# The half-empty sixth tiles of both expert branches packed into one accumulator bank

## What was changed

The sixth tile's 64 up units and 64 gate units share the bank `ps_g[1]`: up in rows 0 to 63, gate in rows 64 to 127. For that, the sixth tile of the up weights holds both, and the gate weights shrink to five tiles. The LoRA weights of the sixth tile keep separate tiles with zeros in the other half, so both add into the same bank over all 128 rows. Behind it, the sixth tile's low part is written into rows 64 to 127 of the high part's tile; `down_a` and `w_down` hold their last 64 rows twice; one matmul of 128 rows then takes high and low at once. ScalarE, VectorE and GpSimd work on 64 partitions for that tile.

```diff
@@ loads of the expert weights
-             "wu": [((al, al, slice(0, HID)), d["w_up"])],
-             "wg": [((al, al, slice(0, HID)), d["w_gate2"])],
+            "wu": [((al, al, slice(0, HID)), d["w_up"]),
+                    ((al, al, slice(HID, HP)), d["w_gate2"][:, :, FULL * P:HID])],
+             "wg": [((al, al, al), d["w_gate2"][:, :, 0:FULL * P])],
...
-             "bg": [((al, slice(0, HID)), d["gate_b"])],
+             "bg": [((al, slice(0, FULL * P)), d["gate_b"][:, 0:FULL * P]),
+                    ((al, slice(HID, HP)), d["gate_b"][:, FULL * P:HID])],
@@ by_tiles, for down_a and w_down
+                ((slice(0, LAST), FULL, al), src[FULL * P:HID, :]),
+                ((slice(LAST, 2 * LAST), FULL, al), src[FULL * P:HID, :])]
@@ helpers
+        def valid(h):
+            return slice(0, LAST if h % HT == FULL else P)
+        def gate_of(h):
+            h %= HT
+            return ps_g[h % 2][LAST:2 * LAST, :] if h == FULL else ps_g[h % 2][:]
+        def up_of(h):
+            h %= HT
+            return ps_g[h % 2][0:LAST, :] if h == FULL else ps_u[h % 2][:]
+        def low_of(hi, lo, h):
+            return (hi, slice(LAST, 2 * LAST)) if h % HT == FULL else (lo, slice(0, P))
+        def down_passes(pe, out, hi, lo, w_h, w_l, h, start, stop, swap):
+            terms = [(hi, w_h), (hi, w_l)] if h == FULL else [(hi, w_h), (lo, w_h), (hi, w_l)]
+            for m, (x, w) in enumerate(terms):
+                a, b = (x, w) if swap else (w, x)
+                last = pe.matmul(out, a, b, start=start and m == 0, stop=stop and m == len(terms) - 1)
+            return last
@@ TensorE, output
-                            three_passes(pe, out, mix_h[:, h, tok], mix_l[:, h, tok],
-                                         wd_h[:, h, :], wd_l[:, h, :], h == 0, False)
+                            down_passes(pe, out, mix_h[:, h, tok], mix_l[:, h, tok],
+                                        wd_h[:, h, :], wd_l[:, h, :], h, h == 0, False, True)
@@ TensorE, step
+                    if h == FULL:
+                        at_least(pe, p1_done, c - 1)
+                        for kt in range(KT):
+                            three_passes(pe, ps_g[j][:], wu_h[:, kt, hid], wu_l[:, kt, hid],
+                                         x2h[k][:, kt, :], x2l[k][:, kt, :], kt == 0, False)
+                        pe.wait_ge(aml_done, 4 * n + 2)
+                        for b_h, b_l, a in ((bu_h, bu_l, 0), (bg_h, bg_l, 1)):
+                            last = three_passes(pe, ps_g[j][:], b_h[:, hid], b_l[:, hid],
+                                                am_h[k][:, a, :], am_l[k][:, a, :], False, a == 1)
...
-                    for out, b_h, b_l, a in ((ps_u[hh % 2], bu_h, bu_l, 2), (ps_g[hh % 2], bg_h, bg_l, 3)):
+                    up = ps_g[hh % 2] if hh == FULL else ps_u[hh % 2]
+                    for out, b_h, b_l, a in ((up, bu_h, bu_l, 2), (ps_g[hh % 2], bg_h, bg_l, 3)):
...
-                        last = three_passes(pe, ps_d[r][:], da_h[:, hh, :], da_l[:, hh, :],
-                                            ch_h[r][hh % 2][:], ch_l[r][hh % 2][:], hh == 0, hh == HT - 1)
+                        last = down_passes(pe, ps_d[r][:], ch_h[r][hh % 2][:], ch_l[r][hh % 2][:],
+                                           da_h[:, hh, :], da_l[:, hh, :], hh, hh == 0, hh == HT - 1, False)
@@ ScalarE, GpSimd and VectorE, the same in each: a slice of partitions
-                    act.activation(ch_f[0][j][:], ps_u[j][:], ACT.Silu).then_inc(s0_done, 1)
+                    on = valid(h)
+                    act.activation(ch_f[0][j][on], up_of(h), ACT.Silu).then_inc(s0_done, 1)
...
+                        on = valid(h - 2)
+                        low, at = low_of(ch_h[r][j], ch_l[r][j], h - 2)
+                        v.tensor_tensor(low[at], ch_f[r][j][on], f32(ch_h[r][j][on]), ALU.subtract
                                         ).then_inc(chl_done, 1)
...
+                    v.tensor_tensor(ch_f[0][j][on], gate_of(h), ch_f[0][j][on], ALU.mult).then_inc(p0_done, 1)
```

More of the change, by code:

```diff
@@ L38 @@
 HP = HT * P
+FULL = HID // P
+LAST = HID - FULL * P
 EPS = 1e-5
@@ L1196, in _ @@
             v.tensor_scalar(soft[:], soft[:], inv[:, 0:1], None, ALU.mult).then_inc(soft_done, 1)
-EXPERT_WEIGHTS = (("au", [KT, P]), ("ag", [KT, P]), ("wu", [KT, HP]), ("wg", [KT, HP]), ("bu", [HP]), ("bg", [HP]),
+EXPERT_WEIGHTS = (("au", [KT, P]), ("ag", [KT, P]), ("wu", [KT, HP]), ("wg", [KT, FULL * P]), ("bu", [HP]), ("bg", [HP]),
                   ("da", [HT, P]), ("wd", [HT, DM]), ("db", [DM]))
@@ L1217, in by_tiles @@
     def by_tiles(src):
-        full = HID // P
-        return [((al, slice(0, full), al), src[0:full * P, :].rearrange("(t p) n -> p t n", p=P)),
-                ((slice(0, HID - full * P), full, al), src[full * P:HID, :])]
+        return [((al, slice(0, FULL), al), src[0:FULL * P, :].rearrange("(t p) n -> p t n", p=P)),
+                ((slice(0, LAST), FULL, al), src[FULL * P:HID, :]),
+                ((slice(LAST, 2 * LAST), FULL, al), src[FULL * P:HID, :])]
     loads = {"au": [((al, al, al), d["up_a"])],
              "ag": [((al, al, al), d["gate_a"])],
-             "wu": [((al, al, slice(0, HID)), d["w_up"])],
-             "wg": [((al, al, slice(0, HID)), d["w_gate2"])],
+            "wu": [((al, al, slice(0, HID)), d["w_up"]),
+                    ((al, al, slice(HID, HP)), d["w_gate2"][:, :, FULL * P:HID])],
+             "wg": [((al, al, al), d["w_gate2"][:, :, 0:FULL * P])],
              "bu": [((al, slice(0, HID)), d["up_b"])],
-             "bg": [((al, slice(0, HID)), d["gate_b"])],
+             "bg": [((al, slice(0, FULL * P)), d["gate_b"][:, 0:FULL * P]),
+                    ((al, slice(HID, HP)), d["gate_b"][:, FULL * P:HID])],
              "da": by_tiles(d["down_a"]),
@@ L1392, in step @@
                     j = h % 2
-                    for out, w_h, w_l, b_h, b_l, a, read in (
+                    if h == FULL:
[7 more added lines that the diff above has]
+                                                am_h[k][:, a, :], am_l[k][:, a, :], False, a == 1)
+                    for out, w_h, w_l, b_h, b_l, a, read in () if h == FULL else (
                             (ps_u[j], wu_h, wu_l, bu_h, bu_l, 0, s1_done),
@@ L1411, in step @@
                     pe.wait_ge(aml_done, 4 * (nn + 1))
-                    for out, b_h, b_l, a in ((ps_u[hh % 2], bu_h, bu_l, 2), (ps_g[hh % 2], bg_h, bg_l, 3)):
+                    up = ps_g[hh % 2] if hh == FULL else ps_u[hh % 2]
+                    for out, b_h, b_l, a in ((up, bu_h, bu_l, 2), (ps_g[hh % 2], bg_h, bg_l, 3)):
                         last = three_passes(pe, out[:], b_h[:, prev], b_l[:, prev],
-                                            am_h[kk][:, a, :], am_l[kk][:, a, :], False, True, True)
+                                            am_h[kk][:, a, :], am_l[kk][:, a, :], False, hh != FULL or a == 3, True)
                     last.then_inc(ug1_done, 1)
@@ L1447, in step @@
                         at_least(act, da_done, c - 3)
-                        act.activation(ch_h[r][j][:], ch_f[r][j][:], ACT.Copy).then_inc(chh_done, 1)
+                        on = valid(h - 2)
+                        act.activation(ch_h[r][j][on], ch_f[r][j][on], ACT.Copy).then_inc(chh_done, 1)
                 if h == 3 and live(n - 1, NBLK):
@@ L1462, in step @@
                     at_least(act, fin_done, 2 * nn)
-                    act.activation(mix_h[:, hh, :], mix_f[mix_slot(h, k)][:], ACT.Copy).then_inc(mixh_done, 1)
+                    on = valid(hh)
+                    act.activation(mix_h[on, hh, :], mix_f[mix_slot(h, k)][on], ACT.Copy).then_inc(mixh_done, 1)
                 if live(c, STEPS):
@@ L1468, in step @@
                     at_least(act, mixf_done, c - 1)
-                    act.activation(ch_f[0][j][:], ps_u[j][:], ACT.Silu).then_inc(s0_done, 1)
+                    on = valid(h)
+                    act.activation(ch_f[0][j][on], up_of(h), ACT.Silu).then_inc(s0_done, 1)
                 if live(c - 1, STEPS):
                     act.wait_ge(ug1_done, c)
-                    act.activation(ch_f[1][1 - j][:], ps_u[1 - j][:], ACT.Silu).then_inc(s1_done, 1)
+                    on = valid(h - 1)
+                    act.activation(ch_f[1][1 - j][on], up_of(h - 1), ACT.Silu).then_inc(s1_done, 1)
             split_am(0, 0, (0, 1))
@@ L1501, in step @@
                         pool.wait_ge(done, c)
-                        pool.tensor_tensor(ch_f[r][j][:], ch_f[r][j][:], wbc[kk][:, r, :], ALU.mult
+                        on = valid(h - 1)
+                        pool.tensor_tensor(ch_f[r][j][on], ch_f[r][j][on], wbc[kk][on, r, :], ALU.mult
                                            ).then_inc(chf_done, 1)
@@ L1506, in step @@
                     at_least(pool, mixl_done, c - 4)
-                    pool.tensor_tensor(mix_f[(mix_slot(h, k) - 1) % 4][:], ch_f[0][j][:], ch_f[1][j][:], ALU.add
```

(15 more changed lines are left out.)

## The program it belongs to

```python
base_up = xt @ w_up.T            # D_MODEL 256, D_HIDDEN 704
base_gate = xt @ w_gate.T
for e in range(8):
    c = jnp.sum(jnp.where(sf == e, wf, 0.0), axis=1)      # two experts per token
    lo_up = 2.0 * (xt @ up_A[e].T @ up_B[e].T)            # rank 16
    lo_gate = 2.0 * (xt @ gate_A[e].T @ gate_B[e].T)
    h_e = silu(base_up + lo_up) * (base_gate + lo_gate)
    ch = c[:, None] * h_e
    mixed_h = mixed_h + ch
    lora_down = lora_down + 2.0 * (ch @ down_A[e].T @ down_B[e].T)
out = mixed_h @ w_down.T + lora_down
```

## Baseline

| what | value |
|---|---|
| timed runs | 2082.69 us median of 3 (2080.89 to 2084.45) |
| profiled execution | 2083.16 us, span 2081.3 us |
| TensorE matmul busy | 1922.3 us (92%), 11814 matmuls |
| TensorE weight load busy | 1697.1 us (82%) |
| VectorE busy | 1480.0 us (71%) |
| GpSimd busy | 1214.0 us (58%) |
| ScalarE busy | 1081.5 us (52%) |

### Its profile

The page is one execution under the profiler, slowest core; times in us unless marked ns, Lnnn a source line. Parts: engine busy times, 40 slices in busy tenths (PEclk is TensorE's granted clock), DMA queues, the critical chain, the costliest instruction groups (busy, mean ns, idle before and its releaser), DMA issues. The chain is left out here.

```text
span 2081.3 us, 33996 instructions
## 1 busy us (share of the span) xinstructions
PE 1922.3 (92%) x11814; PEld 1697.1 (82%) x11814; DVE 1480.0 (71%) x2468; ACT 1081.5 (52%) x1881; POOL 1214.0 (58%) x1730
## 2 busy tenths in 40 slices
PE   3773999999999999999999999998976899999997
PEld 3772888888888888888888888887874688888886
DVE  5894778777777777777777777776556465666663
ACT  3664666556556556556556656554424333333331
POOL 2553666666666666666666666663543455555553
PEclk9886999999999999999999999999997999999998
DMA  3336424423434324433433433431745311211200
GB/s 104 121 131 165 95 63 94 100 65 80 100 67 78 104 65 77 104 66 75 105 66 74 105 70 71 84 62 28 197 142 216 107 56 61 61 51 55 56 21 21
DMA packets 137989, 180.25 MB, mean 87 GB/s; under 512 B 43216, under 2 KB 83312, under 8 KB 137840
## 3 DMA queue, kind: packets, MB, share of 16 engines
q1 hardware_dynamic: 137840, 178.34, 34.8%
HBM read 135.54 MB, written 42.76 MB: 86 GB/s over the span
## 5 line engine op out<-in xcount | busy, mean ns | idle before, releaser
L602 POOL TENSOR_SCALAR mix_dec<-mix_cum,c_cumT 128x256 f32<-128x256 f32 (+1 forms) x1024 | 416.3, 425 | 399.0 <-DVE mix_ps_c L768 390.8
L642 PE MATMUL mix_ps_c<-mix_bc 128*128 128x128 f32 (+1 forms) x3072 | 547.4, 271 | 1.5 <-DVE mix_m_l L777 1.1
L760 DVE TENSOR_TENSOR mix_bc<-mix_ps_p,mix_bc 128x512 fp32r<-128x512 f32 x512 | 347.0, 687 | 191.3 <-ACT mix_bc L723 123.8
L642 PEld LDWEIGHTS mix_ps_c<-mix_bc 128*128 128x128 f32 x3072 | 459.6, 190 | 19.1 <-issue 3.2
L730 ACT ACTIVATE mix_m_h<-mix_ps_c 128x384 fp32r<-128x384 f32 x512 | 249.2, 492 | 412.3 <-DVE mix_ps_c L768 411.9
L71 PE MATMUL mix_ps_p<-m_xh,mix_w_h 128*128 128x512 f32 x1024 | 401.0, 392 | 14.4 <-DVE mix_w_l L737 10.5
L72 PE MATMUL mix_ps_p<-m_xl,mix_w_h 128*128 128x512 f32 x1024 | 401.0, 392 | 0.0
L73 PE MATMUL mix_ps_p<-m_xh,mix_w_l 128*128 128x512 f32 x1024 | 400.5, 391 | 0.0
L608 POOL TENSOR_TENSOR mix_dec<-mix_dec,mix_mask 128x512 f32<-128x512 f32 x256 | 331.1, 1294 | 21.3
L768 DVE TENSOR_TENSOR mix_ps_c<-mix_ps_c,mix_dec 128x384 f32<-128x384 f32 x512 | 283.9, 560 | 66.2 <-PE mix_ps_c L642 65.6
L777 DVE TENSOR_TENSOR mix_m_l<-mix_ps_c,mix_m_h 128x384 fp32r<-128x384 f32 x512 | 274.3, 550 | 22.2 <-ACT mix_m_h L730 4.7
(11 more groups left out here) (235 smaller groups left out, 3302.7 us busy)
## 6 DMA issues: line engine op xcount, KB each, us to landing
mix_cum<-cum_scratch SPq DMA_DIRECT2D x64, 1024.0 KB, 9.2
vT_scratch<-e_vs SPq DMA_DIRECT2D x16, 512.0 KB, 3.0
val_scratch<-e_vtok SPq DMA_DIRECT2D x16, 512.0 KB, 2.7
mix_w_raw<-w_bc SPq DMA_DIRECT2D x32, 256.0 KB, 4.3
mix_vst<-val_scratch SPq DMA_DIRECT2D x128, 64.0 KB, 7.0
mix_vT<-vT_scratch SPq DMA_DIRECT2D x64, 128.0 KB, 2.9
y_scratch<-mix_yst SPq DMA_DIRECT2D x64, 128.0 KB, 2.5
out_yb<-y_scratch SPq DMA_DIRECT2D x64, 128.0 KB, 2.9
```

Of the source, the lines that this page charges most:

```text
L602: last = pool.tensor_scalar(dec[t % 3][:, s, c * SEQ:c * SEQ + w], cum[i % 3][:, j, s * SEQ + c * P:(s + 1) * SEQ], ncumT[:, tile, g * GH ...
L642: return pe.matmul(ps_c[:, s, c * SEQ:c * SEQ + SEQ - c * P], bc[t % 2][:, keys, 0, own], bc[t % 2][:, queries, 1, seen], start=c == 1 and ...
L760: v.tensor_tensor(bc[t % 2][:, 1, b, :], ps_p[(2 * t + b) % PB][:], f32(bc[t % 2][:, 0, b, :]), ALU.subtract).then_inc(bl_done, 1)
```

## Forecast, written ahead of the run

TensorE's pace was taken to bound the experts' stage. Removed matmuls gave 18.5 us over eight blocks; less 2 us of new wait and perhaps a microsecond of weight loads, about 16 us remained: 2067 us, range 2061 to 2073.

## On the chip

Change in run time: -0.34%.

The changed kernel took 2074.9 us, the median of 7 runs (2071.05 to 2078.73), against 2082.64 us before on the same chip (7 runs, 2080.38 to 2084.45). The ratio is 0.9966, with a 95% interval of 0.9954 to 0.9977: faster, by 7.7 us. The forecast was 2067 us, with 2061 to 2073. Of the 18.5 us of matmuls that go, less than half came out at the end.

A forecast was written before the change was run, and what follows sets the result against it.

The forecast's parts named there:

- TensorE's pace: Experts' stage: a removed matmul of 512 columns takes its time between starts, 0.226 us, out of the end.
- the count of what goes: Per block: six matmuls of the sixth tile's first pass, two of down_a, four short output ones; 2.3 us, 18.5 over eight.
- The later start of the sixth tile: Sixth tile waits for the previous tile's second gate product; 12 LoRA matmuls ahead, 2.7 us, should hide that.
- ScalarE, VectorE and GpSimd got no faster: Engines other than TensorE: instructions keep their columns, so no shorter times were expected there.
- The microsecond put down for the added weight loads: Stage before the experts' stage: a few more narrow weight loads may cost a microsecond.
- start from TensorE and mostly move with it: Output's wait for the last mix_l (7.6 us over eight blocks) and up bank's for silu (2.7 us) mostly move with TensorE.
- matmul time that turns into wait: Two matmuls removed just ahead of the output may become wait: up to 3.6 us over eight blocks, 2 counted.
- the 53.9 us that the prediction took for a block: Estimated length of a 276-matmul block, from 615 matmuls in 120 us; used to price short output matmuls at 0.125 us.
- The rival on the slower side: Shorter sixth step exposes the silu-to-low-part chain: 2.5 us or more added wait per block, 2085 us; slower 0.02.

## Looking back

### Why the prediction missed its range

**What was right.** The direction was right, and so were TensorE's pace of 0.227 us for a matmul of 512 columns and the count of what goes: the sixth tile's up and gate step fell from 4.08 to 2.72 us and the output step from 10.15 to 9.66 us, each by what its missing matmuls are worth (1.36 and 0.49 us). The later start of the sixth tile, behind the second gate product, cost nothing in the steady blocks (its step is at pace). ScalarE, VectorE and GpSimd got no faster, as forecast: GpSimd's product takes 1.76 us on 64 partitions and 1.57 us on 128 in the mean, VectorE's products 0.69 us on either. The microsecond put down for the added weight loads had no row behind it, and no run shows it: the fifth tile of the first block started at 1645.2 to 1646.8 us of the span in four kernels with the new loads, at 1645.4 and 1649.2 us in two with the old ones, and at 1652.6 us in the changed kernel's own profile, a scatter wider than the term.

**The step that failed.** The prediction said that the waits behind ScalarE, VectorE and GpSimd "start from TensorE and mostly move with it", and took 2 us, at most 3.6 us, for matmul time that turns into wait. Measured, it is 8.7 us over seven blocks: 16.1 us of matmuls went between the fifth tile of the first block and that of the last, and 7.4 us came out (386.34 to 378.98 us). This one term, more than four times too small, put the time outside the range. It was also looked for in the wrong place, ahead of the output: the two matmuls of `down_a` taken out stand 60 matmuls, 13.6 us, before it and were lost where they stood, while the output's own wait grew by only about 0.1 us in each block. And the 53.9 us that the prediction took for a block hid the waits. It came from two windows that hold no whole number of blocks; a block took 55.2 us, and the matmuls at pace are 53.7 us of it.

**Why the waits did not move along.** They do not follow from TensorE's work alone. In the first tiles of each block ScalarE, VectorE and GpSimd run a loop of their own: VectorE's product, GpSimd's product with the routing weights (mostly 1.7 to 1.8 us), ScalarE's high part (0.6 us), VectorE's low part (0.7 to 2.6 us), the next tile's silu, and VectorE's product again. Before the change a turn took 6.6 to 6.8 us, as much as TensorE's 30 matmuls of a tile (6.8 us), and 8.1 to 8.2 us where the work on the LoRA inputs or on the sums of `down_a` came in between. TensorE stood still behind it for 1.5 us in each block before the change, spread over five steps. That was the warning: a wait that recurs in each block, with the own order of ScalarE, VectorE and GpSimd behind it, is a second limit close to the first one, and time taken from TensorE just ahead of it or inside it only makes TensorE wait longer, here 2.8 us. The busy share hid part of it, since a matmul's recorded duration reaches into the next one: 58.95 us of 60 leave 1.8% idle, the starts show 1.5 of 55.2 us, 2.8%.

**What shows it.** With GpSimd's product and sum cut from 512 to 64 columns in both kernels, TensorE's recurring waits vanish in both but for 0.09 us a block, and the change is worth 2.2 us a block (53.62 to 51.43 us) in place of 0.94 us (55.32 to 54.38 us). Of the 16.1 us of matmuls that go in seven blocks 15.4 us then come out, in place of 7.4 us; the whole kernels differ by 14.1 us (2062.59 and 2048.50 us) in place of 7.7 us. Cutting the product alone in the changed kernel gives the same block, 51.42 us. And two matmuls of down_a put back in each block of the changed kernel, 3.6 us of TensorE's pace in all, left the time where it was (seven blocks took 377.85 us in place of 378.98 us; ratio to the kernel before 0.9967, the changed kernel's 0.9966). So the loop through GpSimd is the main cause: it took about 8 of the 16.1 us. Whether GpSimd's own length counts for more in it, or VectorE's instructions held back while GpSimd runs, is not shown.

**The rival on the slower side** was this same loop (silu, product, routing weight, high and low part), priced at 2.5 us or more of new wait in each block. It added about 1.3 us. It was right about where the danger lay, and it stood in the prediction as an all-or-nothing case when what came was the case between.

### What to carry to other kernels

A TensorE that is 98% busy can still have a second limit a few per cent behind it: compare the time that the other engines need from one tile's product to the next one's with TensorE's time for that tile, before counting removed matmuls as gain. Matmuls removed where TensorE runs unbroken (here the sixth tile and the output) pay in full until the next place at which the loop is waited for; matmuls removed at that place pay nothing. If a few such waits recur in every block, the chain behind them has to get shorter together with TensorE's part.

### What the runs showed of the hardware

Half the partitions did not make an elementwise instruction shorter: on 64 partitions and 512 columns GpSimd's sum took 1.28 us, where it took 1.29 us on 128 undisturbed, and VectorE's product 0.69 us on either.

A low part on VectorE, with two inputs in SBUF, takes 0.68 us alone and 1.3 us when it meets GpSimd's sum; in some blocks it took 2.55 us, through the end of the sum and the whole of GpSimd's next product, which then ran its undisturbed 1.28 us. In the other order VectorE got in between and GpSimd's product took 1.74 us. The product in the loop is met as well: started at 1838.73 us, 0.05 us behind the first expert's low part, it took 1.79 us. The Trainium skill, "SBUF — State Buffer", section "SBUF: two separate sides", says that VectorE with two SBUF inputs and a GpSimd instruction that reads SBUF share one pair of ports, which one of them holds for a whole instruction while the other stands still. The trace agrees: each instruction is lengthened by about the rest of the other one (0.68 to 1.3 us, 1.28 to 1.74 us), and with GpSimd cut to 64 columns in the changed kernel the 64-row low parts took 0.69 us in the mean.
